# Experts' output as tokens by channels, with the routing weights applied behind the down-projection

**Profile.** The page is one execution under the profiler, slowest core; times in us unless marked ns, Lnnn a source line. Parts: engine busy times, 40 slices in busy tenths (PEclk is TensorE's granted clock), DMA queues, the critical chain, the costliest instruction groups (busy, mean ns, idle before and its releaser), DMA issues.

```text
span 80.7 us, 1302 instructions; the slowest of 8 cores (79.1 to 80.7 us)
## 1 busy us (share of the span) xinstructions
PE 68.4 (85%) x352; PEld 51.1 (63%) x352; DVE 53.2 (66%) x122; ACT 33.1 (41%) x61; POOL 26.3 (33%) x40
## 2 busy tenths in 40 slices
PE   3999999999999658799899499799679879899800
PEld 1357978897777146775573489599568657566500
DVE  0011598826538999999998889879973778734310
ACT  0613796660999986980032494223420200000000
POOL 4200000026903415999999999000000000000000
PEclk9999999999999999999999999999999999999995
DMA  0989799996100000000000000000000000000020
GB/s 0 237 180 267 239 379 306 311 320 205 50 8 4 0 0 0 0 0 4 0 0 0 0 8 0 0 0 0 0 4 0 0 0 8 0 0 0 0 81 12
DMA packets 1820, 5.29 MB, mean 66 GB/s; under 512 B 336, under 2 KB 976, under 8 KB 1424
## 3 DMA queue, kind: packets, MB, share of 16 engines
q1 hardware_dynamic: 1376, 4.89, 20.3%
q10 hardware_dynamic: 432, 0.26, 1.2%
HBM read 5.02 MB, written 0.13 MB: 64 GB/s over the span
## 4 chain that ended last, share of the span: by engine, by line
PE 47%; DVE 26%; issue 16%; ACT 4%; DVEq 1%; ACTq 0%
PE bank L318 47%; DVE work L1060 2%; DVE work L1194 2%; DVE work L928 2%; DVE v_base L986 2%; DVE hz L1069 2%; DVE work L1189 1%; DVE rt L1111 1%; DVE bound L923 1%; DVE bound L912 1%; ACT v_exp L672 1%; ACT v_one L679 1%; DVE pair L1154 1%; DVE uC L1048 1%; DVE rt L1158 1%
## 5 line engine op out<-in xcount | busy, mean ns | idle before, releaser
L318 PE MATMUL bank<-warm 128*128 128x512 bf16 x36 | 10.9, 449 | 1.4 <-DVE warm L1004 1.4
L318 PE MATMUL bank<-work,w_down 128*128 128x256 f32 x36 | 9.9, 402 | 1.5 <-DVE work L1194 0.9
L761 ACT ACTIVATE work<-bank 128x512 f32<-128x512 f32 x9 | 5.4, 599 | 10.3 <-PE bank L318 10.3
L318 PEld LDWEIGHTS bank<-work,w_down 128*128 128x128 f32 x36 | 6.1, 189 | 3.3 <-issue 2.3
L1194 DVE TENSOR_TENSOR work<-work,bank 128x512 f32<-128x512 f32 x8 | 5.4, 688 | 3.8 <-PE bank L318 3.8
L318 PEld LDWEIGHTS bank<-warm 128*128 128x128 bf16 x36 | 4.0, 117 | 6.0 <-issue 3.7
L872 POOL TENSOR_TENSOR w_gate_lo<-w_gate,w_gate_hi 128x384 fp32r<-128x384 f32 x6 | 6.8, 1133 | 0.0
L872 POOL TENSOR_TENSOR w_up_lo<-w_up,w_up_hi 128x384 fp32r<-128x384 f32 x6 | 6.2, 1038 | 0.0
L1189 DVE TENSOR_TENSOR work<-work,bank 128x512 f32<-128x512 f32 x9 | 6.1, 682 | 0.0
L837 POOL TENSOR_SCALAR scale<-mod 128x1 f32<-128x1 f32 x1 | 0.2, 236 | 14.9 <-ACT mod L711 14.9
L318 PE MATMUL bank<-h_hi,w_up_hi 128*128 128x256 f32 x18 | 3.8, 291 | 1.2 <-DVE work L1189 1.2
(11 more groups left out here) (194 smaller groups left out, 155.4 us busy)
## 6 DMA issues: line engine op xcount, KB each, us to landing
w_gate<-w_gate_in SPq DMA_DIRECT2D x1, 1152.0 KB, 8.7
w_up<-w_up_in SPq DMA_DIRECT2D x1, 1152.0 KB, 12.1
w_down<-w_down_in SPq DMA_DIRECT2D x1, 1152.0 KB, 14.7
lates<-lates_in SPq DMA_DIRECT2D x1, 272.0 KB, 6.3
setup<-setup_in SPq DMA_DIRECT2D x1, 263.0 KB, 3.6
w_mod<-w_mod_in SPq DMA_DIRECT2D x1, 256.0 KB, 5.8
projs<-projs_in SPq DMA_DIRECT2D x1, 144.0 KB, 4.8
x_sb<-x ACTq DMA_DIRECT2D x1, 128.0 KB, 3.3
```

The source lines that it names most:

```text
L318: return nc.tensor.matmul(out, lhsT, rhs, start=start, stop=stop)
L761: A(sg[:, q % SG_RING], ps_g[q % 2][:], ACT.Silu).then_inc(sg_ready, 1)
```

**Old kernel.**

- time, median of 3 runs: 82.23 us (81.61 to 82.83)
- the profiled execution's own time: 82.24 us
- its span, slowest of 8 cores: 80.7 us (79.1 to 80.7)
- TensorE busy: 68.4 us (85%)
- VectorE busy: 53.2 us (66%)
- ScalarE busy: 33.1 us (41%)
- GpSimd busy: 26.3 us (33%)
- granted TensorE clock, mean by core: 0.964 to 1.000

**Computes.**

```python
h = _layernorm(x) * (1 + ca) + sa
x = x + ga * _L0_attn_ref(h, ...)          # Mamba: convolution, softplus, scan over 16 states
h = _layernorm(x) * (1 + cb) + sb
x = x + gb * _L0_ffn_ref(h, ...)
# _L0_ffn_ref, 16 routed experts and 2 shared units, all of 128 x 128:
topk_idx, tw = _route(x, router_w, bias)   # sigmoid scores, 2 of 4 groups, 4 of 16 experts, scaled by 2.5
combine = (jax.nn.one_hot(topk_idx, E) * tw[..., None]).sum(1)
y = jnp.einsum('etf,efd->etd', jax.nn.silu(h @ gate_w) * (h @ up_w), down_w)
routed = jnp.einsum('etd,te->td', y, combine)
sh = jax.nn.silu(x @ sh_gate_w) * (x @ sh_up_w) @ sh_down_w
return routed + sh
```

**Modification.** The down-projection now takes the activations as the stationary operand and the weights as the moving one, so that its result has tokens as partitions and channels as columns, one 128x128 block for each unit and half of the tokens. A routing weight is then one scalar per partition. The transposition and the spreading of the weights and the products of `weigh` before are gone. ScalarE scales the blocks of pairs 1 to 4 out of PSUM, and GpSimd adds them up; VectorE multiplies and accumulates those of pairs 5 to 8. The shared pair is summed in PSUM with x2 divided by the gate, which TensorE transposes; the gate multiplies the whole at the end, in two halves of tokens, each with its own store. TensorE runs `project_down(q - 3)` behind `gate_up(q)` from pair 4 on, where it ran all of them at the end. The low halves wait for the products behind the scan (`hz1`). The logarithm of the bound is taken from its bits on VectorE, and the steps of the bound stand later in VectorE's order.

```diff
-UP_BANK = [2, 3, 4, 6, 2, 3, 2, 3, 2]
+UP_BANK = [2, 3, 6, 7, 2, 3, 2, 3, 2]
 UP_BEFORE = [None, None, None, None, 0, 1, 4, 5, 6]
-COMB = 4
+DOWN_BANK = [5, 6, 7]
+DOWN = len(DOWN_BANK)
+
+WEIGHED = 4
+LAST_STEPS = 2 * SUB * (PAIRS - 1 - WEIGHED)
...
-        ps_acc, ps_cT, ps_comb = bank[5][:, 0:OWN], bank[7], [bank[6], bank[4]]
+        ps_acc, ps_down = bank[4][:, 0:SUB * DM + DM], [bank[k] for k in DOWN_BANK]
...
                 def store(t):
-                    sp.wait_ge(out_ready, t + 1)
-                    sp.dma_start(out, out_sb[:]).then_inc(out_done, 16)
+                    for s in range(SUB):
+                        sp.wait_ge(out_ready, t * SUB + s + 1)
+                        sp.dma_start(out[s], out_sb[:, s]).then_inc(out_done, 16)
...
-                def spread_weights(t, q):
-
-                    if q == 1:
-                        pe.wait_ge(raw_ready, t * PAIRS + 2 + 1)
-                        pe.wait_ge(mid_dve.sem, mid_dve.done("cT", t))
-                    elif q == 2:
-                        pe.wait_ge(raw_ready, t * PAIRS + 3 + 1)
-                    else:
-                        pe.wait_ge(weighed_ready, t * (PAIRS - 1) + q - 2)
+                def tokens_of(ap, s):
+                    return ap[:, s * P:(s + 1) * P]
+
+                def project_down(t, q):
+
+                    pe.wait_ge(raw_ready, t * PAIRS + q + 1)
+                    if q == 1 and t == 0:
+                        pe.wait_ge(bound_dve, 3)
+                    if DOWN < q <= DOWN + WEIGHED:
+                        pe.wait_ge(weighed_ready, t * WEIGHED + q - DOWN)
+                    if q > DOWN + WEIGHED:
+                        pe.wait_ge(summed, t * LAST_STEPS + 2 * SUB * (q - DOWN - WEIGHED))
                     for i in range(2):
-                        e = 2 * (q - 1) + i
-                        last = mm(ps_comb[q % 2][:, i * OWN:(i + 1) * OWN], pick[:, e:e + 1].broadcast_to([2 * ROW, P]), cT[:], start=i == 0, stop=i == 1)
-                    last.then_inc(comb_ps, 1)
-
-                def project_down(t, q):
-
-                    if q == 0:
-                        pe.wait_ge(raw_ready, t * PAIRS + 1)
-                        if t == 0:
-                            pe.wait_ge(w_big[2], 16)
-                            pe.wait_ge(bound_dve, 3)
-                    else:
-                        pe.wait_ge(weighed_ready, t * (PAIRS - 1) + q)
+                        for s in range(SUB):
+                            last = mm(tokens_of(ps_down[(q - 1) % DOWN], i * SUB + s), tokens_of(act_o[:, q], i * SUB + s), w_down[:, unit(q) + i])
+                    last.then_inc(down_ps, 1)
+
+                def unrouted_sum(t):
+
+                    pe.wait_ge(mid_act.sem, mid_act.done("explog", t))
+                    pe.wait_ge(mid_act.sem, mid_act.done("x2", t))
+                    for s in range(SUB):
+                        mm(tokens_of(ps_acc, s), tokens_of(x2[:], s), ident[:], start=s == 0, stop=False)
+                    mm(tokens_of(ps_acc, SUB), gb_bounded.broadcast_to([P, P]), ident[:], start=False, stop=False)
+                    pe.wait_ge(raw_ready, t * PAIRS + 1)
+                    if t == 0:
+                        pe.wait_ge(w_big[2], 16)
                     for i in range(2):
-                        last = mm(ps_acc, w_down[:, unit(q) + i], act_o[:, q, i * OWN:(i + 1) * OWN], start=q == 0 and i == 0,
-                                  stop=q == PAIRS - 1 and i == 1)
-                    if q == PAIRS - 1:
-                        last.then_inc(acc_ready, 1)
+                        for s in range(SUB):
+                            last = mm(tokens_of(ps_acc, s), tokens_of(act_o[:, 0], i * SUB + s), w_down[:, i],
+                                      start=False, stop=i == 1 and s == SUB - 1)
+                    last.then_inc(acc_ready, 1)
...
-                    for q in range(8):
+                    for q in range(3):
                         gate_up(t, q)
-                        if q == 2:
-                            project_down(t, 0)
-                    pe.wait_ge(mid_dve.sem, mid_dve.done("combine", t))
-                    pe.wait_ge(mid_act.sem, mid_act.done("x2", t))
-                    for s in range(SUB):
-                        last = mm(ps_cT[0:2 * ROW, s * P:(s + 1) * P], combs[:, s].rearrange("p a b -> p (a b)"), ident[:])
-                    last.then_inc(cT_ps, 1)
-                    gate_up(t, 8)
-                    spread_weights(t, 1)
-                    spread_weights(t, 2)
-                    for q in range(1, PAIRS):
+                    unrouted_sum(t)
+                    gate_up(t, 3)
+                    for q in range(4, PAIRS):
+                        gate_up(t, q)
+                        project_down(t, q - 3)
+                    for q in range(PAIRS - 3, PAIRS):
                         project_down(t, q)
-                        if q + 2 < PAIRS:
-                            spread_weights(t, q + 2)
-                        if t == 0 and q == 5:
-                            pe.wait_ge(check_dve, CHECK_STEPS)
-                            pe.wait_ge(sg_ready, PAIRS - 1)
-                            mm(ps_check[0:1, 0:1], bound[:, 16:17], ones[:, 0:1]).then_inc(check_pe, 1)
+                    if t == 0:
+                        pe.wait_ge(check_dve, CHECK_STEPS)
+                        pe.wait_ge(sg_ready, PAIRS - 1)
+                        mm(ps_check[0:1, 0:1], bound[:, 16:17], ones[:, 0:1]).then_inc(check_pe, 1)
...
+                def weigh(t, q):
+
+                    act.wait_ge(down_ps, t * (PAIRS - 1) + q)
+                    if q == 1:
+                        act.wait_ge(mid_dve.sem, mid_dve.done("combine", t))
+                        if t == 1:
+                            act.wait_ge(routed_ready, WEIGHED)
+                    for i in range(2):
+                        for s in range(SUB):
+                            cols, e = slice((i * SUB + s) * DM, (i * SUB + s + 1) * DM), 2 * (q - 1) + i
+                            last = A(weighed[:, q - 1, cols], ps_down[(q - 1) % DOWN][:, cols], ACT.Copy, scale=combs[:, s, e:e + 1])
+                    last.then_inc(weighed_ready, 1)
...
-                    nc.scalar.copy(x2[:], ps_x2).then_inc(md.step("x2"), 1)
+                    if t == 0:
+                        act.wait_ge(front_dve.sem, front_dve.done("inv_gb"))
+                    A(x2[:], ps_x2, ACT.Copy, scale=inv_gb).then_inc(md.step("x2"), 1)
                     act.wait_ge(mid_pe.sem, mid_pe.done("logits", t))
                     A(rt[:, 0], ps_logits[:, 0:SUB * EXPERTS], ACT.Exp, scale=-1.0).then_inc(md.step("explog"), 1)
-                    if t == 0:
-                        act.wait_ge(bound_dve, 3)
-                        A(bound[:, 10:12], bound[:, 10:12], ACT.Ln).then_inc(bound_act, 1)
                     silu_set()
                     for q in range(PAIRS):
                         if q >= SG_RING:
                             act.wait_ge(raw_ready, t * PAIRS + q - SG_RING + 1)
                         act.wait_ge(g_ps, t * PAIRS + q + 1)
                         A(sg[:, q % SG_RING], ps_g[q % 2][:], ACT.Silu).then_inc(sg_ready, 1)
+                        if q == 3:
+                            act.wait_ge(acc_ready, t + 1)
+                            nc.scalar.copy(unrouted[:], ps_acc).then_inc(unrouted_ready, 1)
+                        if q >= PAIRS - WEIGHED:
+                            weigh(t, q - PAIRS + WEIGHED + 1)
...
                 def low_weights():
+                    dve_wait("hz1")
                     for piece in range(PIECES):
                         units = slice(piece * LOW_PIECE, (piece + 1) * LOW_PIECE)
                         for k in range(2):
                             pool.wait_ge(hi_ready, 2 * (piece * LOW_PIECE // 9) + k + 1)
                             G.tensor_sub(w_lo[k][:, units], (w_gate, w_up)[k][:, units], w_hi[k][:, units]).then_inc(lo_ready, 1)
 
+                def tail(t):
+                    pool.wait_ge(weighed_ready, t * WEIGHED + 1)
+                    for q in range(1, WEIGHED):
+                        pool.wait_ge(weighed_ready, t * WEIGHED + q + 1)
+                        if q >= 2:
+                            pool.wait_ge(routed_ready, t * WEIGHED + q - 1)
+                        G.tensor_add(weighed[:, 0], weighed[:, 0], weighed[:, q]).then_inc(routed_ready, 1)
+                    pool.wait_ge(routed_ready, t * WEIGHED + WEIGHED - 1)
+                    G.tensor_add(routed[:], weighed[:, 0, 0:SUB * DM], weighed[:, 0, SUB * DM:]).then_inc(routed_ready, 1)
...
-                    dve.wait_ge(bound_act, 1)
+                    dve.wait_ge(bound_dve, 3)
                     need, need_behind = bound[:, 18:20], bound[:, 24:26]
-                    link.step(V.tensor_scalar(need, bound[:, 10:12], LN_SMALLEST, -1.0, ALU.add, ALU.mult))
```

(110 more changed lines are left out.)

**Predicted.** VectorE's order was taken to bound the start, TensorE and VectorE waiting in turn the expert part. Gains of 1.6 and 1.7 us plus a little at the stores, 3.3 to 3.9 of 82.2, gave 78.6 us (76.6 to 81.2).

**Effect.** Faster: a run takes 3.7% less time than it did.

The kernel after takes 79.37 us (median of 4 runs) against 82.25 us (4 runs). The ratio is 0.9633, with a 95% interval of 0.9588 to 0.9678. The forecast was 78.6 us with a range of 76.6 to 81.2.

A forecast was written before the change was run, and what follows sets the result against it.

The forecast's parts named there:

- The expert part: First gate projection to last sum: 28.8 us against 30.5, a gain of 1.7, from 25.7 TensorE, 1.5 waits, 1.6 sums.
- The start: Ahead of the experts: moving the bound's steps and delaying the low halves frees xs earlier, counted as 1.6 us.
- the moved steps: VectorE's order ahead of the second layernorm: moving the bound's steps frees xs at once, giving 1.4 us.
- the later low halves: GpSimd's low halves starting behind hz1 leave the scan's products undisturbed, for some 0.4 us more.
- the matmul of 128 columns: Down-projection on TensorE: estimated 0.16 us a record, 8 a pair, so 1.3 us a pair and 11.7 for nine.
- The risk I named: Down-projection: narrow moving operands cost as much per record as wide, 0.26 us, 7 us more, giving about 85 us.
- The last sums: Behind the last matmul: four multiply-adds and two products by the gate, some 0.27 us each, 1.6 us for the six.
- The end: Output stores: two should cost about what one did; starting half the output earlier hides a little.

**Why the prediction held, and where its steps were off.**

**The main cause is the new expert part, not the early start.** With the new expert part and the old order ahead of it, the kernel took 79.38 us against 82.60 before, which is the whole gain. With the early start alone it took 84.13 us against 82.60, and 84.84 against 82.40 where the stall on the bound's bank was nearly taken out. The expert part pays because TensorE is busy 23.1 us in it where it was 27.6, and because the down-projections no longer need the routing weights: three of them start before these are written, and they fill waits for VectorE. With all routed down-projections put behind the last gate and up projection, and ScalarE's weighings with them, the kernel took 83.05 us against 82.40 before. On the three cores that kept their clock in that run, the last product still came 2.3 to 2.6 us earlier than before, by the saved work, and 2.1 to 2.4 us later than with the projections in between; on the others a stretch at half the clock came on top.

**The start (predicted: VectorE's steps of the bound hold up the second layernorm, their move gives 1.6 us). Right as read, wrong as a term of the sum.** The layernorm's product started 2.0 us earlier (42.41 us for 44.40) and the experts 1.9 us: 1.4 us from the moved steps, as forecast, and some 0.5 from the later low halves, forecast as 0.4. This is the step that failed: I counted the earlier start as time, but what follows ties on VectorE's queue. The last step of the routing weights started at 59.79 us, 0.5 us later than before. The bound's five steps came back inside the router's chain (51.09 to 52.21 us), and the router's steps of 8 columns moved under GpSimd's low halves, where they took up to 0.97 us instead of 0.15. Counted from the start of the scan, as the median of the eight cores, the last product came at 37.7 us with the early start and at 37.1 without it, -0.6 us where I had put 1.6. In the kernel's time the early start was worth nothing (79.37 us with it, 79.38 without), and that has a second half which I hadn't foreseen either: without it TensorE waited 1.1 us ahead of the experts, and three of the eight cores then ran about 3 us at a granted clock near 0.5 (0.52 from 47 to 50 us on one of them) and reached the last product only at 38.4 us.

**The expert part (predicted: 28.8 us from the first gate projection to the last sum, where it was 30.5). Right in kind, undersized.** From that start it took 27.7 us (44.14 to 71.87), and 30.9 before (46.06 to 77.00): 3.2 us less, where the forecast had 1.7. Part of this gap is a slip of mine: the 30.5 us ended where the last product began, while the 28.8 held the new products whole; against 30.9 the same sum would have said 2.1. The term that was off is the matmul of 128 columns, estimated at 0.16 us a record. 24 of them took 3.16 us, 0.13 each, half of the 0.26 of 256 columns, so that nine pairs cost some 9.5 us and not 11.7. What was left out of the sum is that these projections fill waits of TensorE: with the new expert part alone the last product came 5.3 us earlier than before (37.1 us from the scan's start against 42.4). The risk I named, that narrow operands cost as much as wide ones, didn't come.

**The last sums (predicted: four multiply-adds and two products, 1.6 us behind the last matmul). The size was right, the start was not.** The four took 1.12 us, some 0.26 from one to the next, and the two products 0.48 us. But VectorE was behind TensorE: it worked on the sums of pairs 5 to 7 from 66.39 to 69.58 us and then added GpSimd's part, so that the last four started at 70.35, 1.6 us behind the last down-projection's end. One reason lies in the trace, though no run tried it: the bound's steps over the decays stand ahead of the raw products of pairs 7 and 8 in VectorE's order, and three of them took 1.43 us beside GpSimd's first sum of weighed pairs, where they had taken 0.32 before. The product of pair 7 started at 65.19 us, though its SiLU had ended at 63.23.

**The end (predicted: two stores cost about what one did). Right about the stores, and yet 1.6 to 1.8 us were lost there.** From the last product to the end it was 5.3 us, against 3.7 before in the slowest core's trace and 3.5 as the median of the cores. The prediction had no term for the flag. It is now written behind the last product, so that all engines load it and branch at once, and TensorE's branch of 4.20 us, which had run beside the last sums, stands at the end. With the flag written earlier and nothing else moved, the kernel took 78.64 us (ratio 0.9485, where the whole change has 0.9633). With one store in place of two it took 79.74 us, no gain. What the Trainium skill says on the page "Runtime: NRT & Kernel Launch", in the section on instruction fetch mechanics, fits these records in kind: a taken branch to a place outside what the engine holds must fetch its instructions by DMA before it goes on. No run here shows by itself that the 4.20 us are this fetch.

So the forecast of 78.6 us came within 0.8 us of the measured 79.37 by luck as much as by its mechanism, through errors that cancel. It had 1.6 us from the start, some 2 from the expert part and nothing from the end. The medians of the traces have -0.6, 5.3 and -1.8 us, together 2.9 (from the scan's start to the end 43.0 us against 45.9). How much of the early start's failure is due to the bound's steps, and how much to the later low halves, stays open.

**What to carry to other kernels.**

An earlier start is worth what the next queue does with it: before you count it, follow the engine that ties the stage to the point where it hands over, and see what the moved steps meet there. A product by a routing weight that can wait until after the projection lets the projection run while the router is still at work, and fills waits that may otherwise also cost the clock. Where a kernel ends in a conditional branch, write its flag while other work still runs, and look at the ends of all queues, not only at the store.

**What the runs showed of the hardware that I had not expected.**

- TensorE's branch over the general path took 4.20 us, and 3.3 to 4.7 us over all cores of all traces, where the branch records of the other engines have 0.04 to 0.07 us. VectorE's next record came 3.6 us behind its branch all the same (72.6 to 76.3).
- A VectorE step on 8 columns took 0.97 us beside GpSimd's subtraction of two operands in SBUF, and 0.15 us without it. A product of 512 columns with one operand in PSUM took 0.68 us at either time. The Trainium skill says on the page "SBUF — State Buffer", in the section "Who interferes with whom", that a VectorE instruction with two inputs in SBUF contends with a GpSimd instruction that reads SBUF, and one with at most one such input doesn't, outside some modes. By that rule, the trace agrees for these two.
- After a wait of 3.11 us TensorE's granted clock was 0.50, the level of 1.2 GHz, for some 6 us on one core, and stayed at 1.00 on another after the same wait of 3.10 us in the same execution. Two matmuls of 256 columns took 0.43 us there instead of 0.24. Even a wait of 1.1 us ahead of the experts was followed, about 2 us later, by some 3 us near 0.50 on three of eight cores, in each of the two kernels that have this wait.
- Float32 matmuls of 128 moving columns with a new stationary operand for each leave two records and took 0.13 us a record, half of the 0.26 of those of 256 columns: the weight loads ran beside them (16 of them in 1.87 us).
